# Output projection folded into the first MLP weights, decay scanned on full rows, and new order lists, in a fused attention-and-expert layer

## What was changed

`Wproj` and `Wfc` are multiplied together in the prologue, so that the first MLP layer reads the recurrence's output and no longer the projected one. The recurrence's output is split into high and low (`yh`, `yl`), the folded weights too, and the first MLP layer becomes a thrice product. The projection is made directly in token rows, also as a thrice product. The decay is computed on all 128 partitions: the gate's weights are repeated 16 times per head on the host, and the running decay within chunks is one scan per half over rows of 16 x 33, with a unit column at each chunk's start. The weight pieces use other staging buffers, and the four lists are new.

```diff
-        gf = D[0:HEADS, 0, :, :].rearrange("p h t -> p (h t)")
-        pm = D[0:HEADS, 1:3, :, :].rearrange("p a h t -> p a (h t)")
-        Pf = pm[:, 1, :]
+        LEN = 2 * NC * (CH + 1)
+        df = D[:, :, :, :].rearrange("p i h t -> p (i h t)")[:, 0:LEN].rearrange("p (a c t) -> p a c t", a=2, c=NC)
+        Pf = Ux[:, :, :, :].rearrange("p a e c -> p (a e c)")[:, 0:LEN].rearrange("p (a c t) -> p a c t", a=2, c=NC)
...
# TensorE
+            def fold(tiles):
+                for t in tiles:
+                    h, f = FOLD[t]
+                    for kk in range(2):
+                        last = mm(pf[(2 + t) % 4][:, :], proj_raw[:, 1, kk, h * P:(h + 1) * P], fc_raw[kk][:, f * BLK:(f + 1) * BLK],
+                                  start=(kk == 0), stop=(kk == 1))
+                    last.then_inc(fold_pe, 1)
...
                 if part == "G3":
-                    mm(pg[1][0:HEADS, :], w("wm2")[0:HID, :], m1s[0:HID, :], start=True, stop=True).then_inc(g_pe, 1)
+                    for h in range(2):
+                        mm(pg[1 + h][:, :], wm2[:, h * P:(h + 1) * P], m1s[:, :], start=True, stop=True).then_inc(g_pe, 1)
...
-                if part == "G5":
-                    for h in range(2):
-                        mm(pg[1 + h][:, :], selP[h], Pf[:, :], start=True, stop=True).then_inc(g_pe, 1)
+                if part == "G3" and first(n):
+                    fold(range(2))
...
                 if part == "G13":
-                    for h in range(2):
+                    for i in range(NT):
+                        t_ = slice(i * P, (i + 1) * P)
                         for kk in range(2):
-                            last = mm(pg[2 + h][:, :], wproj[:, kk, h * P:(h + 1) * P], hT[:, kk, :],
-                                      start=(kk == 0), stop=(kk == 1))
-                        last.then_inc(g_pe, 1)
-                if part == "G14":
-                    for i in range(NT):
-                        for h in range(2):
-                            last = tr(pg[i // 2][:, (i % 2) * C + h * P:(i % 2) * C + (h + 1) * P],
-                                      y2T[:, h, i * P:(i + 1) * P])
+                            last = thrice(pg[2 + i // 2][:, (i % 2) * C:(i % 2 + 1) * C], yh[kk][:, t_], yl[kk][:, t_],
+                                          wproj[0][:, kk, :], wproj[1][:, kk, :], i % 2 == 0 and kk == 0, i % 2 == 1 and kk == 1)
...
                         for kk in range(2):
-                            last = mm(pf[1 + m % 2][:, :], wfc[:, kk, m * P:(m + 1) * P], y2T[:, kk, :],
-                                      start=(kk == 0), stop=(kk == 1))
+                            m_ = slice(m * P, (m + 1) * P)
+                            last = thrice(pf[1 + m % 2][:, :], wfc[0][:, kk, m_], wfc[1][:, kk, m_], yh[kk], yl[kk],
+                                          kk == 0, kk == 1)
...
# ScalarE
-                    A(gf[:, :], pg[1][0:HEADS, :], ACT.Sigmoid, bias=w("bm2")).then_inc(g_act, 1)
+                    for h in range(2):
+                        A(df[:, h, :, 1:CH + 1], pg[1 + h][:, :].rearrange("p (c t) -> p c t", c=NC), ACT.Sigmoid,
+                          scale=-1.0).then_inc(g_act, 1)
...
-                    for h in range(2):
-                        A(y2T[:, h, :], pg[2 + h][:, :], ACT.Copy).then_inc(g_act, 1)
...
# VectorE
+                if part == "G11":
+                    for a in range(2):
+                        V.tensor_tensor(rounded(chunked(y2T, a)), outputs(a), chunked(YH, a), ALU.subtract).then_inc(g_dve, 1)
+                if part == "GU0" and first(n):
+                    split(range(2))
+                if part == "G14" and first(n):
+                    gates()
...
-                    V.tensor_tensor_scan(Pf[:, :], pm[:, 0, :], pm[:, 1, :], 0.0, ALU.mult, ALU.add).then_inc(g_dve, 1)
+                    whole_row = "p c t -> p (c t)"
+                    for h in range(2):
+                        V.tensor_tensor_scan(Pf[:, h].rearrange(whole_row), df[:, h].rearrange(whole_row), k("unit"), 0.0, ALU.mult, ALU.add).then_inc(g_dve, 1)
...
# a list, as an example: where the new order of TensorE begins
-        ORDER_PE = ["F1", "G0a", "F2", "G0b", "G1", "F3a", "G2", "F3b", "F4", "G3", "F5", "G5", "F6", "G6a", "G6b",
+        ORDER_PE = ["G0a", "G0b", "F1", "F2", "G1", "F3a", "F3b", "G2", "F4", "G3", "G5", "F5", "G6a", "F6", "G6b",
```

More of the change, by code:

```diff
@@ L26 @@
 WEIGHTS = [
-    ("wm2", 65, HEADS),
-    ("wproj", 128, 2 * C), ("bm1", 64, 1), ("bm2", 16, 1), ("wfc", 128, 2 * FF),
+    ("wm2", 65, 2 * P),
+    ("bm1", 64, 1),
     ("rw1", 64, 65), ("rw2", 65, NE), ("eb1", 128, 2 * NE),
@@ L115, in k @@
             return K[0:parts, at:at + cols]
-        wproj = w("wproj").rearrange("p (k m) -> p k m", k=2)
-        wfc = w("wfc").rearrange("p (k m) -> p k m", k=2)
         ident = k("ident")
-        selP = [k("selP")[:, a * P:(a + 1) * P] for a in range(2)]
+        wm2 = w("wm2")
         def rounded(ap):
@@ L131, in build @@
         we1 = rounded(E1[:, :]).rearrange("p (e m) -> p e m", e=NE)
+        WF = [sb(f"WF{a}", [P, 2, FF]) for a in range(2)]
+        WP = [sb(f"WP{a}", [P, 2, C]) for a in range(2)]
+        wfc, wproj = [rounded(t_[:, :, :]) for t_ in WF], [rounded(t_[:, :, :]) for t_ in WP]
         A_hi, A_lo = sb("A_hi", [P, ACOLS]), sb("A_lo", [P, ACOLS])
@@ L243, in build @@
         relu, square = h2T, hT
+        YH = sb("YH", [P, 2, BLK])
+        yh, yl = [rounded(YH[:, h, :]) for h in range(2)], [rounded(y2T[:, h, :]) for h in range(2)]
+        fc_raw = [t_[:, :, :].rearrange("p a t -> p (a t)") for t_ in (y2, xin[1])]
+        proj_flat = Sx[:, :, :, :].rearrange("p a e c -> p (a e c)")[:, 0:4 * C]
+        proj_raw = proj_flat.rearrange("p (a k m) -> p a k m", a=2, k=2)
         pg_all = ctx.enter_context(nc.psum_tensor("pg", [P, 4, BLK], f32))
@@ L247, in build, with chunked, outputs @@
         pf = [ctx.enter_context(nc.psum_tensor(f"pf{i}", [P, BLK], f32)) for i in range(4)]
+        def chunked(t_, a):
+            return t_[:, :, :].rearrange("p h (i c t) -> p (h i) c t", i=NT, c=CT)[:, :, 2 * a:2 * a + 2, :]
+        def outputs(a):
+            return pg_all[:, 2 * a:2 * a + 2, 0:2 * NT * CH].rearrange("p c (q t) -> p q c t", t=CH)
         const_loaded, gla_loaded, ffn_loaded = sem("const_loaded"), sem("gla_loaded"), sem("ffn_loaded")
@@ L255, in build @@
         split_done = sem("split_done")
+        fc_loaded, proj_loaded, proj_split = sem("fc_loaded"), sem("proj_loaded"), sem("proj_split")
+        fold_pe, fold_act, fold_dve = sem("fold_pe"), sem("fold_act"), sem("fold_dve")
+        FOLD = [(h, f) for h in range(2) for f in range(2)]
         attn_loaded, attn_split = sem("attn_loaded"), sem("attn_split")
@@ L258, in build @@
         flat = "p a b -> p (a b)"
[L261 to L264, removed]
-                   W2[:, :, :, MOE:2 * MOE].rearrange("p k e m -> p (k e) m"), 0),
[L266 to L270, removed]
+        stage = [t_[:, :, :].rearrange(flat) for t_ in (h2T, x1, xin[1])]
+        PIECES = [(v_d[:, 0:1024], stage[0], W_hi[:, 0:1024], W_lo[:, 0:1024], None),
+                  (v_d[:, 1024:2048], stage[1], W_hi[:, 1024:2048], W_lo[:, 1024:2048], None),
+                  (v_d[:, 2048:3072], stage[2], W_hi[:, 2048:3072], W_lo[:, 2048:3072], None),
+                  (n_d[:, :], stage[0], W2[:, :, :, 0:MOE].rearrange("p k e m -> p (k e) m"),
+                   W2[:, :, :, MOE:2 * MOE].rearrange("p k e m -> p (k e) m"), 0),
+                  (v_d[:, 3072:4096], stage[1], W_hi[:, 3072:4096], W_lo[:, 3072:4096], 1),
+                  (e_d[:, 0:1024], stage[0], E1[:, 0:1024], None, 3),
+                  (e_d[:, 1024:2048], stage[1], E1[:, 1024:2048], None, 4),
+                  (v_d[:, 4096:5120], stage[0], W_hi[:, 4096:5120], W_lo[:, 4096:5120], 5),
+                  (v_d[:, 5120:VCOLS], stage[1], W_hi[:, 5120:VCOLS], W_lo[:, 5120:VCOLS], 6)]
         SPLIT_DONE = 2 * len(PIECES) + 1
@@ L368, in _ @@
             for i, (src, buf, _, _, after) in enumerate(PIECES):
-                if i == 3:
+                if i == 2:
+                    sp.wait_ge(fold_pe, 4)
+                if i == 5:
+                    sp.wait_ge(split_done, 2 * 2 + 2)
                     load_x(0, 1)
@@ L437, in emit @@
                     pe.wait_ge(g_dve, done(G_DVE, n, "xl1"))
+                    before(n, g_act, G_ACT, "y2b")
                     for kk in range(2):
@@ L456, in emit @@
                     carry_wait(nc.tensor)
-                    mm(pg[1][0:HEADS, :], w("wm2")[0:HID, :], m1s[0:HID, :], start=True, stop=True).then_inc(g_pe, 1)
+                    for h in range(2):
+                        mm(pg[1 + h][:, :], wm2[:, h * P:(h + 1) * P], m1s[:, :], start=True, stop=True).then_inc(g_pe, 1)
+                    pe.wait_ge(g_dve, done(G_DVE, n, "kv2"))
                     for i in range(NT):
-                        last = mm(pg[2][:, i * HEADS:(i + 1) * HEADS], m1s[:, i * P:(i + 1) * P], w("wm2"),
```

(99 more changed lines are left out.)

80 lines of the change are left out of this document (36 added, 44 removed), and 24 rows, old and new, of tables (ORDER_ACT, ORDER_DVE, ORDER_PE, ORDER_POOL).

## The computation

```python
h = layernorm(x) * (1 + ca) + sa
q, k, v = h @ Wq.T, h @ Wk.T, h @ Wv.T                    # (b, t, 16, 16)
surprise = sigmoid(relu(h @ Wm1.T + bm1) @ Wm2.T + bm2)   # (b, t, 16)
decay = 1.0 - surprise
state = state * decay + surprise * outer(k, v)            # scan over t
y = einsum(q, state)
y = y @ Wproj.T
yn = y * rsqrt(mean(y * y) + eps)
mlp = square(relu(yn @ Wfc.T)) @ Wcp.T
x = x + ga * (y + mlp)
x = x + gb * expert_ffn(layernorm(x) * (1 + cb) + sb)
```

## Where the time went without the edit

| what | value |
|---|---|
| median of 3 runs | 1021.05 us (1020.78 to 1022.59) |
| profiled execution, its own time | 1017.69 us |
| its span in the trace | 1015.9 us |
| TensorE (PE) busy | 884.7 us, 87% of the span |
| VectorE (DVE) busy | 683.1 us, 67% |
| ScalarE (ACT) busy | 475.6 us, 47% |
| GpSimd (POOL) busy | 271.9 us, 27% |
| chain that ended last, share of PE | 68% |
| first and last start of a first-MLP product | 104.8 us and 926.2 us |

### Profiler output for the unedited kernel

How to read it: one execution, slowest core, us unless ns; L and a number is a source line. 1 busy time by engine, 2 the same in 40 slices (tenths; PEclk the granted TensorE clock), 3 DMA queues, 4 the chain that set the end, 5 groups by cost and what they waited for, 6 DMA issues and landing times.

```text
span 1015.9 us, 30614 instructions
## 1 busy us (share of the span) xinstructions
PE 884.7 (87%) x13648; PEld 626.0 (62%) x13696; DVE 683.1 (67%) x1208; ACT 475.6 (47%) x906; POOL 271.9 (27%) x270
## 2 busy tenths in 40 slices
PE   3854998999989998999899998999989998896684
PEld 3543675677567675677567665677656675665443
DVE  3338577747875778757884787757865778746384
ACT  1211544563546553663555543563546454562452
POOL 2410053032700552042700561042700543022000
PEclk9865998999989998999989997999979997998788
DMA  7003000001000000001000000001000000000000
GB/s 286 1 4 110 1 21 3 5 2 42 1 4 4 21 21 3 5 1 42 2 4 3 22 22 3 4 2 42 1 3 5 21 1 3 4 2 21 1 0 21
DMA packets 11043, 19.27 MB, mean 19 GB/s; under 512 B 672, under 2 KB 8992, under 8 KB 10656
## 3 DMA queue, kind: packets, MB, share of 16 engines
q1 hardware_dynamic: 10912, 17.32, 5.0%
HBM read 13.13 MB, written 4.19 MB: 17 GB/s over the span
## 4 chain that ended last, share of the span: by engine, by line
PE 68%; DVE 9%; POOL 9%; ACT 7%; issue 6%; DMA 1%; SPq 0%; POOLq 0%; DVEq 0%; ACTq 0%
PE pf L410 6%; PE pf L411 6%; PE pf L412 6%; PE pg L529 4%; PE pf L639 4%; PE pf L582 4%; PE pf L655 4%; PE pf L656 3%; POOL xn L1224 3%; PE pg L557 3%; PE pg L478 3%; PE pg L410 3%; PE pf L640 3%; PE pg L411 3%; PE pg L412 3%
## 5 line engine op out<-in xcount | busy, mean ns | idle before, releaser
L332 POOL TENSOR_TENSOR idle<-K 128x1 f32<-128x1 f32 x39 | 10.9, 280 | 687.7 <-DVE mv L1138 453.0
L410 PE MATMUL pf<-W_hi,R 128*128 128x256 f32 x384 | 127.0, 331 | 4.1 <-DVE R L1021 2.2
L582 PE MATMUL pf<-y2T,W 128*128 128x512 f32 x256 | 117.7, 592 | 0.0
L1128 DVE SCALAR_TENSOR_TENSOR R<-xn,R 128x512 fp32r<-128x512 f32 x128 | 85.3, 690 | 42.2 <-ACT R L843 27.9
L843 ACT ACTIVATE R<-xn 128x512 fp32r<-128x512 f32 x128 | 79.2, 630 | 73.6 <-DVE xn L1120 60.1
L412 PE MATMUL pf<-W_hi,R 128*128 128x256 f32 x384 | 107.7, 280 | 0.0
L411 PE MATMUL pf<-W_lo,R 128*128 128x256 f32 x384 | 107.6, 280 | 0.0
L1120 DVE SCALAR_TENSOR_TENSOR xn<-pf,W,h2T 128x512 f32<-128x512 f32 x128 | 90.9, 745 | 13.8 <-PE pf L656 10.6
L410 PEld LDWEIGHTS pf<-W_hi,R 128*128 128x128 f32 x384 | 72.4, 189 | 23.8 <-DVE R L1021 10.5
L1016 DVE TENSOR_TENSOR kT<-h2T 128x512 f32<-128x512 f32 x64 | 53.5, 836 | 38.4 <-ACT h2T L785 38.3
L411 PEld LDWEIGHTS pf<-W_lo,R 128*128 128x128 f32 x384 | 72.5, 189 | 10.0 <-issue 10.0
(11 more groups left out here) (196 smaller groups left out, 1998.7 us busy)
## 6 DMA issues: line engine op xcount, KB each, us to landing
xin<-x SPq DMA_DIRECT2D x8, 512.0 KB, 3.8
out<-x SPq DMA_DIRECT2D x7, 512.0 KB, 2.9
y2T<-v SPq DMA_DIRECT2D x3, 512.0 KB, 4.3
W<-w SPq DMA_DIRECT2D x1, 1073.5 KB, 10.8
Qx<-s SPq DMA_DIRECT2D x1, 1024.0 KB, 7.0
BA<-a SPq DMA_DIRECT2D x1, 832.0 KB, 8.6
K<-c SPq DMA_DIRECT2D x1, 567.0 KB, 5.0
Sm<-s SPq DMA_DIRECT2D x1, 512.0 KB, 11.6
```

The source lines that it names most:

```text
L410: mm(out_, a, b, start=start, stop=False, skip_group_check=True)
L582: last = mm(pf[1 + m % 2][:, :], wfc[:, kk, m * P:(m + 1) * P], y2T[:, kk, :], start=(kk == 0), stop=(kk == 1))
L1128: V.scalar_tensor_tensor(Rr(3 + q % 2), whole[:, q % 2, :], 0.0, R[:, q % 3, :], ALU.max, ALU.subtract).then_inc(f_dve, 1)
```

## Expected

TensorE was taken to set the pace in steady blocks: 1021 us before, +48 for its added work over eight blocks, +2 for the prologue, -8 for the new lists, giving 1063 us, range 1036 to 1084 us.

## Measured

The edit saved 1.0% of the run time.

The changed kernel took 1007.57 us (median of 4 runs, 1005.6 to 1011.08); the kernel before took 1021.82 us beside it. The ratio is 0.9897, with a 95% interval of 0.9864 to 0.993: the changed kernel is faster by about 1%, where 1063 us had been forecast.

The account below looks back on a forecast made before the run.

Parts of the forecast that it names:

- the price of a rounded pass: TensorE, per block: first MLP layer 48 passes at 0.42 us, +5.5 us; output projection 24 at 0.28 us, +1.8 us.
- The price of the fp32 layer: First MLP layer before the change: 16 fp32 products of two passes each on TensorE, 14.7 us a block.
- The decay: TensorE, per block: spreading the decay by a selection matrix goes, -2.2 us; a second fp32 gate product comes, +0.9 us.
- What bounds a block: Steady block: TensorE, busy 111.0 of 118 us, sets the pace; work added to it lengthens the block almost one for one.
- The prologue: Before the first MLP product: decay chain and projection's copies leave TensorE's path, fold products (about 7 us) and gates enter; +2 us.
- The lists: Steady blocks: the new order lists win back 1 us a block of TensorE's 7 us idle time, -8 us in all.
- The strongest way to the other side: Prologue 25 us shorter, lists closing about 3.5 us idle a block: 1016 us; chance of faster by over 0.2% was 0.08.

## Afterwards

### Why the prediction was wrong

The forecast was 1063 us (1036 to 1084); the changed kernel took 1007.57 us, 1% less than the kernel before.

- **The failed step: the price of a rounded pass.** A three-pass product, on operands split into a high and a low part, takes three rounded passes on TensorE. The forecast priced the first MLP layer at "48 passes at 0.42 us or 20.2 us: +5.5" a block and the projection at "24 rounded passes of 256 columns at 0.28 us": +1.8. Both figures are the mean duration of one matmul, and matmuls overlap: in the trace of either kernel rounded passes start 0.235 us apart at 512 columns and 0.118 us at 256. By starts a plain fp32 product of 512 columns takes 0.86 us of TensorE and a three-pass product 0.71 us. So the sixteen products of the first MLP layer became 2.4 us a block cheaper, and the projection 1.5 us (four fp32 products of 0.86 us and transposes of 0.87 us before, 2.82 us after).
- **Why the two prices did not match.** The price of the fp32 layer, 14.7 us a block, came near the 13.7 us that the starts give. Its passes stand next to each other in one row of the profile, whose busy time counts an overlap once (117.7 us for 256 matmuls of 592 ns). The neighbours of a rounded pass stand in two other rows, so that its row's busy time is a sum of whole durations. Two kinds of price were mixed in one sum.
- **The decay: right.** The spreading of the decay by a selection matrix went, 1.9 us a block (2.2 forecast), and the second gate product came, 0.8 us (0.9 forecast). With the point on passes TensorE's work fell by 2.4 + 1.5 + 1.9 - 0.8 = 5.0 us a block, where +6.0 was forecast.
- **Main cause of the outcome.** TensorE's work became cheaper and not dearer, and the three-pass first MLP layer carries most of the measured gain: with that layer put back to plain fp32 the changed kernel stood at 0.9972 of the kernel before (0.994 to 1.0004), not at 0.9897 (0.9864 to 0.993).
- **What bounds a block: the second step that failed.** The forecast said that TensorE sets the pace and that a block follows its work almost one for one. In the kernel before TensorE is busy for 105.7 of 112.7 us of a period, which fits; after the change the rule no longer held. With the right prices the forecast's own sum would have been 1021 - 40 + 2 - 8 = 975 us, 33 us below what was measured; 8 of the 33 are the credit for the lists, told below. TensorE's work fell by 5.0 us a block and the mean period by 1.6 us (114.4 to 112.8).
- **Why 5.0 us a block gave only 1.6.** In six blocks TensorE now reaches the fifth product of the second MLP layer 3.2 us before its operand, the low part of VectorE's fifth square of the first layer's output, is ready (waits of 19.8 us in all, 2.2 before). In five of the six the passes behind the wait then ran at TensorE's lower clock, which cost about another 1.3 us. VectorE stands behind GpSimd's tail: the last block's final normalisation (5.8 + 2.4 + 2.4 us), then the next block's rstd, then a normalisation that precedes that square in VectorE's list. The first MLP stage has no such tail beside it, and its period fell by 3.9 us (114.0 to 110.1), the other six by 1.2 us on average. With the three GpSimd steps cut to a quarter of their tokens the kernel took 0.9634 of the time before, and the period fell to 109.8 us (in the slowest of its four executions), 4.6 us under the kernel before and close to the 5.0. That the two agree so closely is partly chance, since the kernel before was not run with the same three steps cut. In that shortened kernel the plain fp32 layer cost 23 us; in the changed kernel it cost 7.6 us. The cut removes two things at once, the late rstd and GpSimd's slowing of VectorE's squares; cutting only the first of the three steps gained nothing that can be told from noise (0.9873), since GpSimd's two other steps then ran beside two of the squares' operations and made them 4.3 us longer.
- **The prologue: right in size.** +2 us was forecast; the first MLP product starts at 105.8 us, not 104.8. In the other traces of the changed kernel with its own lists and prologue it starts at 103.0 to 105.1 us, so the difference is within the scatter. The products that multiply the two weight matrices took 6.9 us of the chain, and TensorE waited 5.4 us for the gates, as the forecast had them; the decay chain on 16 partitions went.
- **The lists: wrong.** -8 us was credited. With the old lists and one entry of VectorE's moved the changed kernel took 0.9894 of the time before, as with the new lists (0.9897). Left wholly as they were, the old lists cost 1.5% over the kernel before, since VectorE's new split then held up the MoE output; the new lists on the old kernel cost 10%.
- **The strongest way to the other side** (1016 us, from a prologue 25 us shorter and idle time closed by the lists) came near the time by luck: neither the prologue nor the lists gave it.

The Trainium skill, in "Perfetto Trace Analysis", section "Identifying the Most-Contended Engine", says that matmul busy share is not a good measure of how close a kernel is to roofline, because pipelined matmuls look smaller in the trace. This trace agrees that busy time misleads, but the other way round: a pass of 512 columns looks longer (0.40 us in flight, 0.235 us apart), and by busy time the new first layer is dearer (156 against 117.7 us), by starts cheaper. The Trainium skill, in "FP8 and Floating Point Precision", section "TensorE Precision Notes", counts true fp32 as four passes through the array. By that, as an estimate, three rounded passes would cost three quarters of an fp32 product; the trace shows 0.71 / 0.86 = 0.83, the same direction.

What stays open: the expert stage was 1.4 us a block shorter after the change (35.1 to 33.7 us), with unchanged products on TensorE. The mean granted clock of that stage was 0.91 before and 0.96 after, that is 6.6 and 2.8 us a block at the lower of the two levels (1.2 and 2.4 GHz), so the clock may be a part of it. It is not shown to be all: in the changed kernel with plain fp32 the stage took 34.7 us at 0.93, in the one with three GpSimd steps cut 33.9 us at 0.92. These are single executions, and another one of the changed kernel had a mean clock of 0.919 in place of 0.936 and took the same time (1007.58 and 1007.56 us).

### What to carry to other kernels

Price a matmul by the distance between starts in a back-to-back stretch of the timeline, not by the duration of one, and price both sides of an exchange the same way. When the bounding engine is made cheaper, look in the same trace for the wait that stands just behind it: here a wait of 0.4 us for a square, in six of eight blocks, announced that GpSimd's tail was nearly level with TensorE. When work moves to another engine, that engine's order list has to be read again, since an entry that was empty may now stand ahead of something that others wait for.

### What the runs showed of the hardware

A two-input VectorE operation of 128x512 fp32 with its inputs in SBUF took 0.69 us alone and 2.78 to 2.88 us while GpSimd ran a two-input operation of 2.65 to 2.72 us. Cutting a GpSimd step ahead of these moved such operations together and gained nothing. Beside GpSimd's one-input steps of 1.46 us each, in the changed kernel, the low parts took 0.92 to 0.94 us, and the squares 0.69 us as when alone, so these steps did not block VectorE for their whole length. After TensorE's wait of 3.24 us the granted clock from 348.30 to 351.00 us was 0.50, the lower of its two levels (1.2 and 2.4 GHz), and the passes of 256 columns started 0.21 us apart, not 0.118:

```profile
348.33 0.58 PE L432 MATMUL pf<-W_hi,R 128*128 128x256 f32 x1 [3.24 <-DVE R L1071]
348.71 0.41 PE L433 MATMUL pf<-W_lo,R 128*128 128x256 f32 x1
348.92 0.41 PE L434 MATMUL pf<-W_hi,R 128*128 128x256 f32 x1
```

The twelve passes behind the wait took 2.72 us in place of 1.42, so a short wait on TensorE cost more than its own length.
